# A two-layer image network on eight cores: 1/rms of a chunk kept in the PSUM bank of its sum of squares

## The chip, the cores and the metric

One Trainium2 chip, all eight cores. Every core computes two images of the sixteen by itself; the cores exchange nothing. The time is the device time of the slowest core in microseconds, the median of several runs.

## The reference

Two layers, each `x + f(gn(x))` on images of 256 channels by 64 x 64 pixels (4096 columns). The change touches the first layer alone, and of it the RMS norm over the channels at its start:

```python
def rmsnorm(x, g):
    inv = jax.lax.rsqrt(jnp.sum(x * x, axis=1, keepdims=True) + 1e-12)
    return x * inv * (g * x.shape[1] ** 0.5)[None, :, None, None]
...
xn = rmsnorm(x, g_norm)
qkv = jnp.einsum('bchw,oc->bohw', xn, W_qkv)
...
q = jax.nn.softmax(q, axis=-2)
k = jax.nn.softmax(k, axis=-1)
context = jnp.einsum('bhdn,bhen->bhde', k, v)
out = jnp.einsum('bhde,bhdn->bhen', context, q) * SCALE
...
x = x + _L0_conv_ref(_gn(x), ...)
x = x + _L1_conv_ref(_gn(x), ...)
```

The second layer (depthwise convolution, linear attention, projection) takes most of the time and is left as it is.

## The kernel before

Channels lie on the 128 partitions, two halves (k = 0, 1) of 128 channels each. The first layer works on eight chunks (c = 0 to 7) of 512 columns. Each engine runs its own list in order, written out in the code, and the engines wait for each other on semaphores.

The life of a chunk c in the first layer:
- GpSimd makes the group-normalised chunk (`affine`, L603) in one of four buffers HBA; ScalarE squares it (L832); GpSimd adds the two halves of the squares (L643).
- TensorE sums over the partitions with a matrix of ones: `total`, L1404, a matmul in 32 bits that shows as two passes, into PSUM bank TBANK (bank 4). There is one such bank.
- ScalarE makes 1/rms of it in `rms`: Ln (L769) from the bank into a buffer INVA in SBUF, which has two slots, then Exp with scale -0.5 (L771) in place in that slot.
- VectorE multiplies the chunk by it, 128x1024 with 1/rms spread over both halves (L1328, "the multiply"). s_xn counts these multiplies, s_ln the Ln, s_inv the Exp.
- The product is split into two 16-bit parts: the upper by ScalarE (L814, L819), the lower ("lower half") by VectorE (L1264) or GpSimd (L627). In the first image VectorE makes all the lower halves, in the second only those of chunks 0 and 1.
- TensorE projects: keys (`project_k`, L1423), V rows and Q rows (`project_rows`, L1436, 24 matmuls each). VectorE takes the maxima of the keys (L1283), ScalarE their exponentials; TensorE turns these (`turn_k`), VectorE copies them out (L1313) and TensorE multiplies them with V (`context`, L1458). Of Q VectorE takes the maxima of each row and head (L1297, "the row maxima"), subtracts them (L1301); ScalarE takes the exponentials (L738), VectorE sums and scales (L1316, L1318, L1320), TensorE turns them (`turn_q`).

The chunk loop staggers this. One turn c of it, with what it works on:
- TensorE, `chunk0(img, c)`: `turn_k` of c-4, `turn_q` of c-5, `project_k` of c-2, `total` of c+1, V rows of c-2, `context` of c-4, Q rows of c-2.
- VectorE, `chunk0(img, c)`: key maxima of c-3, the sum over the context of c-5, row maxima and subtraction of c-3, copy, sum and scaling of c-4, the multiply of c, and (first image) the lower half of c-1.
- ScalarE, `normalise(img, c)`: exponentials of keys and copy of V of c-3, Ln and Exp of c, the upper half of c-1, the exponentials of Q of c-3, squares of c+2.
- GpSimd, `prepare(img, c)`: `affine` of c+1, in the second image the lower half of c-1, the sum of squares of c+2; in the first image also products of convolution weights for the second layer (L614, L622), which run on behind the loop.

`total` of chunk c+1 may overwrite the bank only when nobody needs chunk c's sum there any more:

```python
def total(sums, img, c, bank, ready, signal, used, ring):

    pe.wait_ge(ready, img * NC + c + 1)
    if c >= ring:
        pe.wait_ge(used, img * NC + c + 1 - ring)
    MM_(PS[:, bank, :], ones, sums[:, c % 2, :], start=True, stop=True).then_inc(signal, 1)
```

with `used` = s_ln and `ring` = 1: it waits until the Ln of chunk c has read the bank. The first turns of the second image (`total` of its chunks 0 and 1, the multiply of its chunk 0) are written into the last output chunks of the first image's second layer (`finish`), between its output products (L1670) and VectorE's updates of X (L1248). After the loop the output of the attention is made in 4-product steps from L1741 on, the first layer is added to X, and the second layer follows.

Of the kernel before, what the change touches and what calls it, by code (L numbers as in the profile page):

```python
# [22 lines left out]
ALU, ACT = mybir.AluOpType, mybir.ActivationFunctionType  # L23
# [5 lines left out]
P = 128  # L29
KT = CH // P  # L30
C = 512
NC = N // C
# [69 lines left out]
def bc(ap, shape):  # L102
    return ap.broadcast_to(shape)


def two_layers(nc, x, cst, w0t, vecs, woutt, w1t, pwp, dwp, wpd, wpa, out):

    ctx = ExitStack()
    with ctx:
# [62 lines left out]

        flat = QKV[:, :, :, :, :, :].rearrange("p a b c d e -> p (a b c d e)").bitcast(F32)
        SQA = flat[:, 0:4 * C].rearrange("p (s k n) -> p s k n", s=2, k=KT)
        SQSA, INVA, EK = (flat[:, j * C:(j + 2) * C].rearrange("p (s n) -> p s n", s=2) for j in (4, 6, 8))
        HBA = flat[:, 10 * C:10 * C + NH * KT * C].rearrange("p (s k n) -> p s k n", s=NH, k=KT)
        QS = flat[:, 2 * TY * RB * (NB + 1) * WP // 3:2 * TY * RB * (NB + 1) * WP // 3 + N]
        EKT = KTb
# [52 lines left out]
        def const(j):  # L231

            return CO[:, CSC + j:CSC + j + 1]
# [36 lines left out]
        s_sqs = sem("s_sqs")  # L270
# [471 lines left out]
        def _(act):  # L742
# [21 lines left out]
            def rms(buf, c, img, bank, ready, ln, inv, used, uses, shift):  # L764

                act.wait_ge(ready, img * NC + c + 1)
                if c >= 2:
                    act.wait_ge(used, uses * (img * NC + c - 1))
                act.activation(buf[:, c % 2, :], PS[:, bank, :], ACT.Ln, bias=const(E_RMS)).then_inc(ln, 1)  # L769
                act.wait_ge(ln, img * NC + c + 1)  # L770
                act.activation(buf[:, c % 2, :], buf[:, c % 2, :], ACT.Exp, scale=-0.5, bias=const(shift)).then_inc(inv, 1)  # L771
# [31 lines left out]
            def normalise(img, c):  # L803

                if img == 0 and c == SPLIT_W1:
                    act.wait_ge(s_w1c, 1)
                    for q in range(PAIRS):
                        for k in range(KT):
                            act.activation(spread_half(q, 0, k), spread(q, k), ACT.Copy, scale=WSC[:, 1:2]).then_inc(s_w1h, 1)
                if 0 <= c - 3 < NC:  # L810
                    attend0(act, img, c - 3)
                if c == 1:
                    act.wait_ge(s_xn, img * NC + c)
                    act.activation(XN[:, c - 1, 0, :, :], HBA[:, (c - 1) % NH, :, :], ACT.Copy).then_inc(s_hi, 1)  # L814
                if 0 <= c < NC:
                    rms(INVA, c, img, TBANK, s_ss, s_ln, s_inv, s_xn, 1, L_XS0)
                if 1 < c <= NC:
                    act.wait_ge(s_xn, img * NC + c)
                    act.activation(XN[:, c - 1, 0, :, :], HBA[:, (c - 1) % NH, :, :], ACT.Copy).then_inc(s_hi, 1)  # L819
                if 0 <= c - 3 < NC:  # L820
                    exp_q(act, img, c - 3)
                if 0 <= c - 5 < NC:
                    act.wait_ge(s_qt, img * NC + c - 4)
                    act.activation(QS[:, (c - 5) * C:(c - 4) * C], PS[:, 6, :], ACT.Copy).then_inc(s_qs, 1)
                if img == 0:
                    for m in HIGH_STEPS.get(c, ()):
                        conv_high(m)
                if c + 2 < NC:
                    if c + 2 >= 2:
                        act.wait_ge(s_sqs, img * NC + c + 1)  # L830
                    for k in range(KT):
                        act.activation(SQA[:, c % 2, k, :], RAW[:, c + 2, k, :], ACT.Square, scale=RS[:, k:k + 1],  # L832
                                       bias=NBI[:, k:k + 1]).then_inc(s_sq, 1)
# [112 lines left out]
        def _(dve):  # L946
# [330 lines left out]
            def chunk0(img, c):  # L1277

                d = c - 3
                if 0 <= d < NC:  # L1280
                    done = img * NC + d + 1
                    dve.wait_ge(s_kp, done)
                    V.tensor_reduce(KMX[:, d:d + 1], PS[:, KBANK + d % 2, :], AX, ALU.max).then_inc(s_kmx, 1)  # L1283
                    dve.wait_ge(s_kmx, done)
                    if d == 0:
                        V.tensor_scalar(KNB[:, 0:1], KMX[:, 0:1], NKS[:, 0:1], None, ALU.mult).then_inc(s_kb, 1)
                    else:
                        dve.wait_ge(s_kb, done - 1)
                        V.tensor_scalar(KNB[:, d:d + 1], KMX[:, d:d + 1], NKS[:, 0:1], KNB[:, d - 1:d], ALU.mult,
                                        ALU.min).then_inc(s_kb, 1)  # L1290
                if 0 <= c - 5 < NC:
                    accumulate(img, c - 5)
                if 0 <= d < NC:
                    done = img * NC + d + 1
                    qv = PS[:, QBANK, :].rearrange("p (j h d) -> p j h d", j=4, d=D0)
                    dve.wait_ge(s_qp, img * NC + d + 1)
                    V.tensor_reduce(QX[:, d % 2, :, :], qv, AX, ALU.max).then_inc(s_qmx, 1)  # L1297
                    dve.wait_ge(s_qmx, img * NC + d + 1)
                    if d >= 2:
                        dve.wait_ge(s_qt, img * NC + d - 1)  # L1300
                    V.tensor_tensor(QM[:, d % 2, :].rearrange("p (j h d) -> p j h d", j=4, d=D0), qv,  # L1301
                                    bc(QX[:, d % 2, :, :].rearrange("p j (h o) -> p j h o", o=1), [P, 4, HEADS0, D0]),
                                    ALU.subtract).then_inc(s_qsub, 1)
                if img == 0 and c == SPLIT_W1:
                    scale_taps()
                    for q in range(PAIRS):
                        split_w1(q)
                d = c - 4
                if 0 <= d < NC:
                    dve.wait_ge(s_ket, img * NC + d + 1)  # L1310
                    if d >= 2:
                        dve.wait_ge(s_ctx, img * NC + d - 1)
                    V.tensor_copy(EKT[:, d % 2, :, :].rearrange("p j m -> p (j m)"), PS[:, KTBANK, :]).then_inc(s_ekt, 1)  # L1313
                    qm = QM[:, d % 2, :].rearrange("p (j h d) -> p j h d", j=4, d=D0)
                    dve.wait_ge(s_qe, img * NC + d + 1)
                    V.tensor_reduce(QSM[:, d % 2, :, :], qm, AX, ALU.add).then_inc(s_qsum, 1)  # L1316
                    dve.wait_ge(s_qsum, img * NC + d + 1)
                    V.reciprocal(QR[:, d % 2, :, :], QSM[:, d % 2, :, :]).then_inc(s_qr, 1)  # L1318
                    dve.wait_ge(s_qr, img * NC + d + 1)
                    V.tensor_tensor(qm, qm, bc(QR[:, d % 2, :, :].rearrange("p j (h o) -> p j h o", o=1), [P, 4, HEADS0, D0]),  # L1320
                                    ALU.mult).then_inc(s_qn, 1)
                if c == 1:
                    low0(img, 0)
                if c < NC:
                    hb = HBA[:, c % NH, :, :]
                    dve.wait_ge(s_h, img * 2 * NC + 2 * c + 2)
                    dve.wait_ge(s_inv, img * NC + c + 1)
                    V.tensor_tensor(hb, hb, bc(INVA[:, c % 2:c % 2 + 1, :], [P, KT, C]), ALU.mult).then_inc(s_xn, 1)  # L1328
                if c == 2 or (3 <= c <= NC and img == 0):
                    low0(img, c - 1)  # L1330
                if img == 0 and c == 0:
                    across(1, 4, 2)
                if img == 0 and c == 2:
                    scale_weights()
# [54 lines left out]
        def _(pe):  # L1389
# [9 lines left out]
# [6 lines that stand above are left out]
# [273 lines left out]
            def chunk0(img, c):  # L1678

                d, e = c - 2, c - 4  # L1680
                if 0 <= e < NC:
                    turn_k(img, e)
                if 0 <= c - 5 < NC:
                    turn_q(img, c - 5)
                if 0 <= d < NC:
                    project_k(img, d)
                if c + 1 < NC:
                    total(SQSA, img, c + 1, TBANK, s_sqs, s_ss, s_ln, 1)
                if 0 <= d < NC:
                    project_rows(img, d, VBANK, 2 * HID, s_vc, s_vp)  # L1690
                if 0 <= e < NC:
                    context(img, e)
                if 0 <= d < NC:
                    project_rows(img, d, QBANK, 0, s_qsub, s_qp)
# [116 lines left out]
```

## Time and profile before

| | |
|---|---|
| median of three runs | 921.62 us |
| profiled execution, first to last instruction on the slowest core (its span) | 910.1 us |
| spans of the eight cores | 899.6 to 910.1 us |
| TensorE, VectorE, ScalarE, GpSimd busy | 84%, 75%, 50%, 35% of the span |
| first layer, chunk loop of the first image | about 30 to 109 us |
| first layer, chunk loop of the second image | about 476 to 546 us |
| the multiply (L1328), 16 of them | 24.3 us of VectorE |

The span counts from the first instruction to the last of the core; the time of a run has some 11.5 us more around it. The profile shows one execution, whose own time stands nowhere but in its span. Busy shares are means over stages with different limits, so the chunk loops are read by themselves, from the timeline and the chain of work that ended last. A row of a timeline gives the start, the length, the engine, the line, what is written from what, and in brackets the idle time before it and what ended that.

### The profile page before, as it was taken

How to read it: one execution, taken by the hardware profiler on the slowest of the kernel's cores; microseconds unless marked ns; L12 is line 12 of the kernel's file. 1: busy time of each engine (PE TensorE's matmuls, PEld its weight loads, DVE VectorE, ACT ScalarE, POOL GpSimd, SP SyncE). 2: the span in 40 equal slices, each digit the busy share in tenths (PEclk: the TensorE clock that was granted, in tenths of full speed). 3: DMA queues.
4: the chain of work that ended last, by engine and by line, in shares of the span. 5: the costliest groups of instructions: out<-in, count | busy, mean ns of one | idle time of the engine just before them, and what ended most of it. 6: DMA issues, size and time to landing. Idle time of an engine off the chain costs nothing.

```text
span 910.1 us, 27155 instructions; the slowest of 8 cores (899.6 to 910.1 us)
## 1 busy us (share of the span) xinstructions
PE 765.5 (84%) x11810; PEld 447.8 (49%) x11810; DVE 680.0 (75%) x1068; ACT 458.1 (50%) x714; POOL 317.6 (35%) x331
## 2 busy tenths in 40 slices
PE   0588694998998999898798979489999799989986
PEld 0256442464545646444465754246544464645444
DVE  4899668767777756699778984876767785678786
ACT  0687593635456443124568747454443644422562
POOL 0769967300144200014259705760013440001432
PEclk9999796999999999999899989799999999999999
DMA  8142440026642022784138100002555200266416
GB/s 253 53 129 49 99 146 0 7 70 147 147 115 61 1 47 66 204 229 124 36 107 244 46 2 0 1 1 68 121 138 147 71 1 2 68 142 160 113 37 183
DMA packets 58181, 82.72 MB, mean 91 GB/s; under 512 B 6864, under 2 KB 35280, under 8 KB 57040
## 3 DMA queue, kind: packets, MB, share of 16 engines
q1 hardware_dynamic: 58064, 80.99, 33.4%
q8 instruction: 94, 1.54, 0.7%
q14 instruction: 23, 0.19, 0.1%
HBM read 31.06 MB, written 13.11 MB: 49 GB/s over the span
## 4 chain that ended last, share of the span: by engine, by line
PE 58%; DVE 24%; issue 7%; ACT 4%; POOL 2%; DMA 2%; SPq 1%; DVEq 0%; POOLq 0%; ACTq 0%
PE PS L1643 15%; PE PS L1561 12%; DVE CT L1122 6%; PE PS L1670 4%; PE PS L1508 4%; PE PS L1741 3%; PE PS L1750 3%; PE PS L1585 2%; PE PS L1491 2%; PE PS L1475 2%; PE PS L1436 2%; DVE ST L1030 2%; PE PS L1628 2%; PE PS L1518 2%; DMA XN<-in_x 1%
## 5 line engine op out<-in xcount | busy, mean ns | idle before, releaser
L1643 PE MATMUL PS<-CT,CW 64*32 64x512 f16 x5760 | 181.3, 384 | 19.6 <-issue 10.9
L702 POOL TENSOR_TENSOR OQ<-OQ,DN 128x512 f32<-128x512 f32 x24 | 32.5, 1352 | 384.9 <-ACT DN L904 384.9
L1122 DVE COPY CT<-CT 32x2176 f16<-32x2176 f16 x192 | 152.2, 793 | 10.4 <-DMA CT<-QKV 4.4
L1643 PEld LDWEIGHTS PS<-CT,CW 64*32 64x32 f16 x5760 | 81.2, 93 | 91.5 <-issue 37.6
L1561 PE MATMUL PS<-XN,W 128*128 128x512 f16 x528 | 115.3, 379 | 4.5 <-DVE QKV L1132 3.5
L1132 DVE SCALAR_TENSOR_TENSOR QKV<-PS,QKV 128x512 f16<-128x512 f32 x96 | 65.3, 690 | 48.4 <-ACT QKV L871 48.4
L871 ACT ACTIVATE QKV<-PS 128x512 f16<-128x512 f32 x96 | 56.9, 597 | 72.1 <-PE PS L1561 67.6
L1561 PEld LDWEIGHTS PS<-XN,W 128*128 128x128 f16 x528 | 51.0, 98 | 68.4 <-DVE QKV L1132 5.1
L897 ACT ACTIVATE KTb<-PS 128x512 f32<-128x512 f32 x32 | 19.1, 595 | 90.8 <-PE PS L1585 90.8
L715 POOL TENSOR_TENSOR QAL_SPLIT<-QA,QAH_SPLIT 128x512 fp32r<-128x512 f32 x28 | 39.7, 1419 | 67.2 <-ACT QAH_SPLIT L932 67.2
L1491 PE MATMUL PS<-QS_SPLIT,PD 128*128 128x512 f32 x192 | 55.2, 427 | 7.1 <-ACT QS_SPLIT L801 4.2
L1670 PE MATMUL PS<-QAH_SPLIT,PA 128*128 128x512 f32 x128 | 46.5, 446 | 10.9 <-DVE QAL_SPLIT L1237 10.6
L596 POOL TENSOR_TENSOR CT<-QKV 128x512 f32<-128x512 f16 x32 | 43.9, 1385 | 30.9 <-DVE QS_SPLIT L1101 18.3
L1248 DVE SCALAR_TENSOR_TENSOR X<-PS,VEC,X 128x512 f32<-128x512 f32 x64 | 45.0, 744 | 12.9 <-PE PS L1670 12.6
L1436 PE MATMUL PS<-W,XN 128*128 128x128 f16 x768 | 47.6, 219 | 5.2 <-ACT VTb L733 5.2
L1436 PEld LDWEIGHTS PS<-W,XN 128*128 128x128 f16 x768 | 43.9, 98 | 14.7 <-ACT VTb L733 7.6
L1491 PEld LDWEIGHTS PS<-QS_SPLIT,PD 128*128 128x128 f32 x192 | 35.5, 190 | 24.8 <-issue 9.4
L880 ACT ACTIVATE KTb<-PS,MX 124x512 f32<-124x512 f32 x36 | 24.7, 687 | 45.0 <-PE PS L1508 45.0
L1508 PE MATMUL PS<-I,QKV 128*124 128x128 f16 x576 | 40.1, 223 | 2.0 <-DVE QKV L1132 2.0
L1142 DVE TENSOR_SCALAR VTb<-PS,MX 124x512 f32<-124x512 f32 x36 | 27.0, 750 | 19.4 <-PE PS L1508 18.6
L643 POOL TENSOR_TENSOR QKV<-QKV 128x512 f32<-128x512 f32 x16 | 24.6, 1537 | 40.4 <-ACT QKV L832 39.4
L1508 PEld LDWEIGHTS PS<-I,QKV 128*124 128x124 f16 x576 | 35.6, 136 | 4.5 <-DVE QKV L1132 2.6
(179 smaller groups left out, 1537.7 us busy)
## 6 DMA issues: line engine op xcount, KB each, us to landing
CT<-QKV SPq DMA_DIRECT2D x192, 144.5 KB, 2.8
X<-in_x SPq DMA_DIRECT2D x4, 2048.0 KB, 11.6
QA<-OQ SPq DMA_DIRECT2D x64, 128.0 KB, 3.1
out_y<-X SPq DMA_DIRECT2D x16, 512.0 KB, 4.4
CW<-wc_split SPq DMA_DIRECT2D x48, 160.0 KB, 3.3
XN<-in_x SPq DMA_DIRECT2D x14, 512.0 KB, 6.3
WPA<-in_wpa SPq DMA_DIRECT2D x16, 128.0 KB, 3.2
wc_split<-CW SPq DMA_DIRECT2D x24, 80.0 KB, 1.8
```

Of the source, the lines that this page charges most:

```text
L596: pool.tensor_tensor(QF[:, c % QRING, :].rearrange("p (b w) -> p b w", w=W), padded(2, 0, HB8 * bh, HB8, t), padded(2, 1, HB8 * bh, HB8, t ...
L715: pool.tensor_tensor(QAL[:, d % 2, :], attended(d), QAH[:, d % 2, :].bitcast(F32), ALU.subtract).then_inc(s_fal, 1)
L871: act.activation(padded(ty, 0, HB8 * bh, HB8, t), PS[:, n % 4, :].rearrange("p (b w) -> p b w", w=W), ACT.Copy, scale=PROJ).then_inc(s_phi, 1)
L1122: V.tensor_copy(CT[to:to + 32, m, :, h, 0:NB * WP], CT[low:low + 32, m, :, h, WP:(NB + 1) * WP]).then_inc(s_cth, 1)
L1132: V.scalar_tensor_tensor(out=padded(ty, 1, HB8 * bh, HB8, t), in0=PS[:, n % 4, :].rearrange("p (b w) -> p b w", w=W), scalar=PROJ, in1=pad ...
L1248: V.scalar_tensor_tensor(out=xs, in0=PS[:, OBANK[d % 3] + k, :].rearrange("p (b w) -> p b w", w=W), scalar=VEC[:, 7, k:k + 1], in1=xs, op0 ...
L1436: last = MM_(PS[:, bank, j * P:(j + 1) * P], XN[:, d, b, k, j * P:(j + 1) * P], W0[:, a, k, o:o + HID], start=(i == 0), stop=(i == 3 * KT ...
L1491: last = MM_(PS[:, OBANK[d % 3] + k, :], PD[:, a, k * P:(k + 1) * P], QNS[:, b, d % 2, :], start=((a, b) == SPLIT[0]), stop=False)
L1508: last = MM_(PS[0:TP, DBANK[u % 2] + ty, j * P:(j + 1) * P], stretch(ty, a, 4 * u + j), I16[:, :], start=(a == 0), stop=(a == 1))
L1561: last = MM_(PS[:, n % 4, :].rearrange("p (c b w) -> p c b w", c=NC // 2, w=W), W1[:, a, k, ty, :], half_rows(b, k, bh, t), start=(i == 0) ...
L1643: last = MM_(PS[32 * g:32 * g + 32, 2 * m + R, :].rearrange("p (b w) -> p b w", w=W), CW[64 * R:64 * R + 64, n % CWR, g % 2, a, dx, :], mv ...
L1670: last = MM_(PS[:, OBANK[e % 3] + k, :], PA[:, a, k * P:(k + 1) * P], (QAH, QAL)[b][:, e % 2, :], start=False, stop=((a, b) == SPLIT[-1]))
```

## The change

The buffer INVA is gone. ScalarE writes Ln back into the PSUM bank that holds the sum of squares, and Exp in place there too; VectorE's multiply takes its second operand from that bank. So the bank is in use until the multiply has read it, and `total` of the next chunk waits for s_xn, the multiply of the chunk before, instead of s_ln. The wait of `rms` for a free slot of INVA goes with the buffer. The order of instructions on each engine stays the same, in number too. `rms` itself stays for the output norm of the first layer.

```diff
-        SQSA, INVA, EK = (flat[:, j * C:(j + 2) * C].rearrange("p (s n) -> p s n", s=2) for j in (4, 6, 8))
+        SQSA, EK = (flat[:, j * C:(j + 2) * C].rearrange("p (s n) -> p s n", s=2) for j in (4, 8))
...
                 if 0 <= c < NC:
-                    rms(INVA, c, img, TBANK, s_ss, s_ln, s_inv, s_xn, 1, L_XS0)
+                    mean = PS[:, TBANK, :]
+                    act.wait_ge(s_ss, img * NC + c + 1)
+                    act.activation(mean, mean, ACT.Ln, bias=const(E_RMS)).then_inc(s_ln, 1)
+                    act.wait_ge(s_ln, img * NC + c + 1)
+                    act.activation(mean, mean, ACT.Exp, scale=-0.5, bias=const(L_XS0)).then_inc(s_inv, 1)
...
                     dve.wait_ge(s_inv, img * NC + c + 1)
-                    V.tensor_tensor(hb, hb, bc(INVA[:, c % 2:c % 2 + 1, :], [P, KT, C]), ALU.mult).then_inc(s_xn, 1)
+                    V.tensor_tensor(hb, hb, bc(PS[:, TBANK:TBANK + 1, :], [P, KT, C]), ALU.mult).then_inc(s_xn, 1)
...
                 if c + 1 < NC:
-                    total(SQSA, img, c + 1, TBANK, s_sqs, s_ss, s_ln, 1)
+                    total(SQSA, img, c + 1, TBANK, s_sqs, s_ss, s_xn, 1)
```

## Rows read from the trace of the kernel before

**Rows 1.** Busy time by stretch: stretch and length in us, each engine busy (instructions), granted clock.

```profile
52.30:81.60 29.30, 24.42 (x378) 18.07 (x376) 28.74 (x44) 23.34 (x38) 24.72 (x28) 1.00 0.36 107
...
53.00:58.00 5.00, 2.19 (x15) 1.02 (x13) 4.93 (x8) 2.32 (x5) 4.93 (x6) 1.00 0.59 180
...
102.00:104.50 2.50, 0.95 (x35) 0.58 (x33) 2.43 (x4) 1.22 (x2) 2.50 (x4) 0.59 0.39 93
```

**Rows 2.** The chain that ended last, 52 to 83 us, shares by line.

```profile
by line: issue 28.1%; DVE XN L1264 15.4%; DVE QKV L1328 10.6%; DVE KTb L1313 8.2%; DVE KMX L1283 7.9%; DVE KVM L1297 7.9%; DVE KVM L1316 7.8%; DVE QA L1301 4.7%; DVE KVM L1318 3.4%; DVE KNB L1289 2.2%; DVE X L1023 2.1%; DVE CX L1274 1.5%; D
```

**Rows 3.** Timeline of VectorE, first image: start, length, line, tiles, shapes, count.

```profile
59.45 1.22 DVE L1328 TENSOR_TENSOR QKV<-QKV 128x1024 f32<-128x1024 f32 x1
...
62.73 0.68 DVE L1297 TENSOR_REDUCE KVM<-PS 128x16 f32<-128x512 f32 x1
...
66.35 1.21 DVE L1328 TENSOR_TENSOR QKV<-QKV 128x1024 f32<-128x1024 f32 x1
...
73.21 2.43 DVE L1328 TENSOR_TENSOR QKV<-QKV 128x1024 f32<-128x1024 f32 x1
```

**Rows 4.** Timeline, first image: Ln on ScalarE, total and Q rows on TensorE.

```profile
71.07 0.68 ACT L769 ACTIVATE QKV<-PS,CO 128x512 f32<-128x512 f32 x1
...
71.90 1.10 PE L1404 MATMUL PS<-QKV,CO 128*128 128x512 f32 x2 [0.45 <-ACT QKV L769]
...
74.66 1.51 PE L1436 MATMUL PS<-W,XN 128*128 128x128 f16 x24
```

**Rows 5.** Single lines: durations ns min/median/max; the last two: busy us, mean ns | idle.

```profile
L769 ACT ACTIVATE QKV<-PS,CO x16: 666/682/689, 32.7 to 517.2; 128x512 f32<-128x512 f32 x16
L771 ACT ACTIVATE QKV<-QKV,CO x16: 721/722/723, 33.4 to 517.9; 128x512 f32<-128x512 f32 x16
L792 ACT ACTIVATE PS<-PS,CO x32: 630/644/665, 267.7 to 892.9; 128x512 f32<-128x512 f32 x32
L794 ACT ACTIVATE PS<-PS x32: 582/582/583, 268.4 to 893.6; 128x512 f32<-128x512 f32 x32
L1096 DVE TENSOR_TENSOR CT<-CT,PS x32: 671/687/689, 270.0 to 894.7; 128x512 f32<-128x512 f32 x32
L1320 DVE TENSOR_TENSOR QA<-QA,KVM x16: 691/803/2585, 58.4 to 541.1; 128x512 f32<-128x512 f32 x16
L1328 DVE TENSOR_TENSOR QKV<-QKV x16: 1211/1320/3158, 34.6 to 522.2; 128x1024 f32<-128x1024 f32 x16
...
L1328 DVE TENSOR_TENSOR QKV<-QKV 128x1024 f32<-128x1024 f32 x16 | 24.3, 1517 | 3.6 <-ACT QKV L771 3.5
...
L1320 DVE TENSOR_TENSOR QA<-QA,KVM 128x512 f32<-128x512 f32 x16 | 17.5, 1093 | 0.6
```

**Rows 6.** Timeline, start of the first image.

```profile
33.52 2.04 PE L1404 MATMUL PS<-QKV,CO 128*128 128x512 f32 x2 [0.87 <-ACT QKV L769]
...
34.65 1.22 DVE L1328 TENSOR_TENSOR QKV<-QKV 128x1024 f32<-128x1024 f32 x1
...
37.68 2.04 PE L1404 MATMUL PS<-QKV,CO 128*128 128x512 f32 x2 [1.90 <-ACT QKV L769]
...
47.29 0.69 DVE L1297 TENSOR_REDUCE KVM<-PS 128x16 f32<-128x512 f32 x1 [1.49 <-PE PS L1436]
```

**Rows 7.** Timeline, end of the first output stage and loop of the second image.

```profile
478.31 1.02 PE L1404 MATMUL PS<-QKV,CO 128*128 128x512 f32 x2
...
479.84 1.22 DVE L1328 TENSOR_TENSOR QKV<-QKV 128x1024 f32<-128x1024 f32 x1
...
480.97 1.40 DVE L1248 SCALAR_TENSOR_TENSOR X<-PS,VEC,X 128x512 f32<-128x512 f32 x2
...
482.92 1.10 PE L1404 MATMUL PS<-QKV,CO 128*128 128x512 f32 x2 [2.18 <-ACT QKV L769]
...
490.82 0.69 DVE L1297 TENSOR_REDUCE KVM<-PS 128x16 f32<-128x512 f32 x1 [0.83 <-PE PS L1436]
...
516.57 0.69 DVE L1297 TENSOR_REDUCE KVM<-PS 128x16 f32<-128x512 f32 x1 [0.71 <-PE PS L1436]
```

## The prediction

> **What bounds the kernel now.** I read the page first, then the clock of the cores, then the chain that ended last, and last the timeline of the two stretches in which the changed lines run: 24 to 109 us (first image) and 475 to 546 us (second). Outside them nothing is touched. In the loop of the first image VectorE is busy 28.74 of 29.30 us and TensorE 24.42 [rows 1], and the chain that ended last runs there almost wholly through VectorE: its lines and "issue" (here the time between two VectorE instructions) stand ahead of all else [rows 2]. So a turn of the chunk loop lasts as long as VectorE's list: 6.90 us from the multiply (L1328) at 59.45 to the one at 66.35, then 6.86 to 73.21 [rows 3]. In the second image GpSimd makes most lower halves, and the turns are shorter: the row maxima of Q (L1297) start at 490.82 in turn 3 and at 516.57 in turn 7, 6.44 us a turn [rows 7].
>
> **What VectorE and TensorE give each other in a turn.** TensorE's turn c does, in this order, the keys of chunk c-2, the sum of squares total(c+1), V rows of c-2, context, Q rows of c-2. VectorE's turn c+1 can't begin its row maxima before those Q rows are done, and ends in the multiply of chunk c+1. From the start of total to the end of the Q rows, V rows and context between them, TensorE takes 71.90 to 74.66 + 1.51 = 76.17: 4.27 us [rows 4]. From the row maxima at 62.73 to the end of the multiply at 66.35 + 1.21 = 67.56 VectorE takes 4.83 us [rows 3]. Today these two overlap: total waits only for the Ln of the chunk before, and at 71.90 it starts 3.7 us ahead of the end of that chunk's multiply (73.21 + 2.43 = 75.64).
>
> **The change, part by part.**
> *The new wait.* total(c+1) now waits for the multiply of chunk c (s_xn in place of s_ln). Behind it on TensorE's queue stand V rows, context and Q rows, and VectorE's next row maxima wait for the Q rows. This closes a ring: multiply, hand-off, total to Q rows, hand-off, row maxima to multiply. The hand-off into total takes some 0.15 us (Ln ends at 71.07 + 0.68 = 71.75, total starts at 71.90 [rows 4]), the other I take as 0.05. The ring is 4.27 + 4.83 + 0.20 = 9.3 us against 6.9. Seen from VectorE: between the end of a multiply (59.45 + 1.22 = 60.67) and the row maxima (62.73) it has 2.06 us of other work, which is all that covers the wait [rows 3]; TensorE needs 0.15 + 4.27 = 4.42. Uncovered are 2.36 us a turn in the first image, and some 1.9 where no context is due yet (an estimate).
> total(4) to total(7) gate the Q rows of chunks 1 to 4, so four turns in each image pay this, the first of them without context. total(1) to total(3) belong to the starts.
> *Start of the first image.* total(1) began at 33.52 and must now wait for the multiply, 34.65 + 1.22 = 35.87, so it runs from 36.0 for 2.04 us to 38.0 [rows 6]. Behind it TensorE has the turning of the weight maxima; VectorE waits for that, and then has lower half 0 (as wide as the multiply, 1.2) and the multiply of chunk 1 (1.2). With about 1.0 us for the small steps of the maxima (an estimate, between 0.5 and 1.5) that multiply ends at about 41.3, and total(2) starts at 41.4 in place of 37.68 [rows 6]. From there to the row maxima at 47.29 TensorE works its list nearly without a gap, so they move by the same 3.7.
> First image: 3.7 + 1.9 + 3 x 2.36 = 12.7.
> *Start of the second image.* total(1) of the new image stands among the last output products of the old one. It ran at 478.31 and now waits for the multiply that ends at 479.84 + 1.22 = 481.06: 2.85 later with its hand-off [rows 7]. The last products and VectorE's last update (480.97 to 482.37) move with it, to 485.2. Behind the update come lower half 0 and the multiply of chunk 1, 1.2 each, and only then total(2): 487.6 against 482.92, 4.7 later. In the next link Ln and Exp are shorter (below), so the row maxima move by 4.5.
> From row maxima to row maxima the first turn is 2 x 0.7 + 1.21 + 0.2 + 3.8 = 6.6 us, and three more take 9.2 each, 34.2 in all; before they were 516.57 - 490.82 = 25.75 [rows 7]. That adds 8.4. The last turn holds the slowest L1320 of all, 2.58 us beside GpSimd against 0.69 [rows 5]; whether it meets GpSimd again is open, so half of these 1.9 is given back. Second image: 4.5 + 8.4 - 0.9 = 12.0.
> *The multiply reads PSUM.* A product of 128x1024 with one PSUM operand does not stand in the trace. The nearest is L1096, 128x512 with a PSUM operand: 671 to 689 ns, always; L1320, with both operands in SBUF, is 691 at its fastest and 2585 at its slowest, the multiply itself 1211 to 3158 [rows 5]. Width for width PSUM costs the same, and the long tail goes. Bounds: 1.21 and twice 0.689 = 1.38 us; I take 1.21, as the two narrow forms are equal at their fastest. On the path of the first image the multiply at 73.21 gives back 2.43 - 1.21 = 1.2, another one some 0.3: -1.5. In the second image this is already in the 9.2.
> A rule that speaks against this: the Trainium skill, "VectorE: DVE Perf Modes", section on the TRN2 errata, gives VectorE a fixed 120 cycles with a PSUM source and 58 with an SBUF source. By it each multiply would be some 0.06 us longer and the sum 0.6 us higher (an estimate from that page); L1096 against L1320 does not show it.
> *Ln and Exp in place.* The same pair stands elsewhere: Ln 644 ns and Exp 582 from PSUM to PSUM, against 682 and 722 [rows 5], 0.18 us a chunk. In the ring ScalarE is ready before VectorE reaches the multiply, so it counts only at the starts, where it is in the numbers above.
> **Sum.** 12.7 - 1.5 + 12.0 = 23.2 us. The profiled execution has a span of 910.1 us; with the 11.5 around it that is the median of the runs, 921.6. So 933.3 as span, 944.8 as time. Bounds: multiplies of 1.38 add 1.7 (ten on the path); other collisions of VectorE with GpSimd may add in each of the eight ring turns the 0.4 us by which L1320's mean (1093 ns) stands above its fastest [rows 5], 3.2, or vanish in all sixteen L1320, -6.4.
>
> **Rivals.**
> *Collisions fall away.* VectorE and GpSimd meet less when VectorE stands idle 2.4 us a turn and the multiply takes no part. For it: the tails of L1328 and L1320 [rows 5]. Against it: GpSimd's list is as long as before. With -6.4, and 2 us because GpSimd's extra work of the first image would end sooner against VectorE's tail: 936.
> *The clock falls.* The loop stretch of rows 1 is four turns, so TensorE has 24.42 / 4 = 6.1 us of work a turn and would stand idle some 3 us in each ring turn. In the loop's tail, at 102 to 104.5, it was busy 0.95 of 2.5 us and the granted clock was 0.59, between the levels of 2.4 and 1.2 GHz; but at 53 to 58 it was busy 2.19 of 5.0 and kept 1.00 [rows 1]. If four of the eight ring turns ran at 1.2 GHz, total to Q rows would take 1.85 times as long (2.04 against 1.10 for total [rows 4, 6]), 3.6 us a turn: 959.
> The Trainium skill, "TensorE: Matmul & The Clock Gate", section on HAM oscillation, says that idle gaps between groups of matmuls put the clock back to half, and that this is paid again in each round. By that rule this rival would be the forecast; the stretch at 53 to 58 us speaks against it.
> *The wait is hidden (the other side).* If the Q rows were done before VectorE wants them, the wait would cost nothing, and what the multiply's tail takes would be all: 16 x (1517 - 1211) ns = 4.9 [rows 5], so 917. It decides where TensorE's 4.42 us fit into the 2.06 that cover them; they are too long by more than half.
>
> **How the numbers follow.** Forecast 0.67 at 944.8, its own range 938 to 951; collisions 0.20 at 936; clock 0.10 at 959; hidden 0.03 at 917. About 2% (18.4 us, to 940.0) is what a measurement of this kernel can tell from no change. Slower by more: six sevenths of the forecast (0.58), a tenth of the collisions (0.02) and the clock (0.10): 0.70. Faster by over 2%: 0.01, the end of the hidden case. The rest, 0.29, lies within. The range, 931 to 958, leaves out the hidden case, the low end of the collisions and the upper half of the clock case.
>
> **What would show it.** Right: total waits 2 to 3 us in every ring turn for VectorE's multiply, and the row maxima wait for the Q rows; ring turns of 9.2 to 9.3 us in both images; the multiply at 1.21 us without a tail; Ln 0.64 and Exp 0.58; all later stages as long as now. Wrong: turns near 7 us with no such wait (hidden), a granted clock under 1.00 inside the ring turns (clock), a multiply well over 1.4 us, or a delay that a later stage takes up.

## The result and the profile after

The changed kernel takes 952.62 us (median of six runs, 948.00 to 965.69), the kernel before 921.35 (909.47 to 935.62): slower, by a ratio of 1.0384 [1.0303, 1.0465]. Disturbed runs count in both medians and not in the ratio. The profiled execution took 950.76 us with a span of 948.7 on core 0.

The forecast of 944.8 had the sign and the place, and its range, 931 to 958, holds the time. In spans, however, the change cost 948.7 - 910.1 = 38.6 us, where the sum said 23.2. Two errors pulled against each other: the 11.5 us that the prediction set around the span are 950.76 - 948.7 = 2.1 us here, so the base was some 9 us too high, and the cost was 15 us too low. That the time falls into the range is in part luck.

Where the time went, by the start of the first output product behind the loop (L1745, before L1741), as a mean over the eight cores: it starts at 129.23 us in the first image, before at 108.28 (+20.95). From there to the same product of the second image it is 453.53 us, before 434.63 (+18.9). On core 0 the rest of the span is 364.2 us, on the core shown of before 364.1: behind the second loop nothing moved. (Lines from Ln on have numbers higher by 4 or more: Ln is L818, Exp L820, and behind them a line is 4 higher than before.)

The stretches of the first image's ring turns, from multiply to multiply; beside them a gap of TensorE (74.10 to 77.07) and the total behind it (77.07 to 79.10) (columns as in [rows 1]):

```profile
64.70:75.71 11.01, 8.02 (x96) 5.71 (x96) 7.61 (x12) 6.59 (x11) 5.43 (x7) 0.85 0.00 1
...
74.10:77.07 2.97, 0.00 (x0) 0.03 (x1) 2.90 (x6) 2.76 (x5) 0.12 (x1) 0.84 0.00 0
75.71:91.92 16.21, 9.16 (x96) 6.73 (x96) 10.97 (x12) 6.82 (x11) 14.51 (x22) 0.72 0.24 57
77.07:79.10 2.03, 2.03 (x4) 0.81 (x5) 1.86 (x3) 0.09 (x1) 2.03 (x1) 0.50 0.05 12
...
91.92:102.97 11.05, 9.69 (x152) 7.52 (x152) 6.91 (x13) 5.66 (x9) 0.18 (x1) 0.79 0.04 10
```

VectorE, busy 28.74 of 29.30 us before [rows 1], now is busy 7.61 of 11.01: it waits. The turns, 6.9 us before [rows 3], are 11.0, 16.2 and 11.05. In the stretch in which TensorE idles ahead of total (74.10 to 77.07) the granted clock leaves 1.00, and while total runs it is 0.50, the 1.2 GHz level.

The chain that ended last, 54 to 105 us, shares by line, against [rows 2]:

```profile
by line: PE PS L1440 28.6%; issue 16.7%; PE PS L1408 16.0%; DVE QKV L1332 12.0%; DVE KTb L1317 5.0%; DVE KVM L1320 4.7%; DVE QA L1305 3.0%; PE PS L1462 2.7%; PE PS L1416 2.7%; PE PS L1451 2.6%; DVE XN L1268 2.4%; DVE KVM L1322 2.1%; DVE KVM
```

Before it ran through VectorE's list. Now total (L1408) and the V and Q rows (L1440) hold 44.6% of it, and the multiply hands over to them: the ring.

The timeline of that stretch, VectorE, TensorE and GpSimd, against [rows 3, 4]:

```profile
64.70 1.21 DVE L1332 TENSOR_TENSOR QKV<-QKV,PS 128x1024 f32<-128x1024 f32 x1
66.06 2.05 PE L1408 MATMUL PS<-QKV,CO 128*128 128x512 f32 x2 [3.20 <-DVE QKV L1332]
...
71.95 0.69 DVE L1301 TENSOR_REDUCE KVM<-PS 128x16 f32<-128x512 f32 x1 [1.21 <-PE PS L1440]
...
75.71 1.21 DVE L1332 TENSOR_TENSOR QKV<-QKV,PS 128x1024 f32<-128x1024 f32 x1
77.07 2.05 PE L1408 MATMUL PS<-QKV,CO 128*128 128x512 f32 x2 [2.98 <-DVE QKV L1332]
78.91 2.77 PE L1440 MATMUL PS<-W,XN 128*128 128x128 f16 x24
...
86.72 1.71 POOL L614 TENSOR_TENSOR X<-X 128x160 f32<-128x160 f32 x4
87.25 4.75 DVE L1324 TENSOR_TENSOR QA<-QA,KVM 128x512 f32<-128x512 f32 x1
88.39 1.40 POOL L622 TENSOR_TENSOR OK<-X,OK 128x640 f16<-128x640 f32 x1
89.74 1.71 POOL L614 TENSOR_TENSOR X<-X 128x160 f32<-128x160 f32 x4
...
91.92 1.21 DVE L1332 TENSOR_TENSOR QKV<-QKV,PS 128x1024 f32<-128x1024 f32 x1
93.28 2.04 PE L1408 MATMUL PS<-QKV,CO 128*128 128x512 f32 x2 [7.05 <-DVE QKV L1332]
...
102.79 1.53 POOL L622 TENSOR_TENSOR DN<-X,DN 128x640 f16<-128x640 f32 x1 [11.34 <-ACT DN L755]
...
102.97 1.21 DVE L1332 TENSOR_TENSOR QKV<-QKV,PS 128x1024 f32<-128x1024 f32 x1
```

Three things stand here. Each total waits about 3 us for the multiply, and the row maxima (L1301) wait for the Q rows, as the ring says. Total then takes 2.05 us where it took 1.10, and V rows 2.77 where they took 1.50. And one scaling product, L1324 at 87.25, lasts 4.75 us in place of 0.69: it ends 0.55 us after the last of GpSimd's products, which run without a gap up to 91.45. The multiply behind it is late, and the next total waits 7.05.

Single lines, against [rows 5], with one row of those that waited for the multiply:

```profile
L1332 DVE TENSOR_TENSOR QKV<-QKV,PS x16: 1202/1210/1222, 34.0 to 560.7; 128x1024 f32<-128x1024 f32 x16
...
  PE PS L1408: 41.3, 12
...
L818 ACT ACTIVATE PS<-PS,CO x16: 640/654/662, 32.1 to 555.7; 128x512 f32<-128x512 f32 x16
L820 ACT ACTIVATE PS<-PS,CO x16: 662/662/662, 32.7 to 556.3; 128x512 f32<-128x512 f32 x16
L1324 DVE TENSOR_TENSOR QA<-QA,KVM x16: 691/937/4755, 64.1 to 579.5; 128x512 f32<-128x512 f32 x16
```

The multiply is 1.21 us and has no tail, as costed. Ln and Exp together take 1.32 us, before 1.40: a gain of 0.09 us where 0.18 was expected: this Exp takes 662 ns and not the 582 of its model L794, whose row shows no second operand.

The second image, against [rows 7]:

```profile
497.60 1.21 DVE L1332 TENSOR_TENSOR QKV<-QKV,PS 128x1024 f32<-128x1024 f32 x1
...
503.09 1.41 DVE L1252 SCALAR_TENSOR_TENSOR X<-PS,VEC,X 128x512 f32<-128x512 f32 x2 [4.28 <-PE PS L1674]
...
507.13 2.04 PE L1408 MATMUL PS<-QKV,CO 128*128 128x512 f32 x2 [4.08 <-DVE QKV L1332]
...
516.34 0.69 DVE L1301 TENSOR_REDUCE KVM<-PS 128x16 f32<-128x512 f32 x1 [2.47 <-PE PS L1440]
...
522.85 0.69 DVE L1301 TENSOR_REDUCE KVM<-PS 128x16 f32<-128x512 f32 x1 [3.05 <-PE PS L1440]
...
528.45 2.05 PE L1408 MATMUL PS<-QKV,CO 128*128 128x512 f32 x2 [3.90 <-DVE QKV L1332]
...
535.13 0.69 DVE L1301 TENSOR_REDUCE KVM<-PS 128x16 f32<-128x512 f32 x1 [1.21 <-PE PS L1440]
...
540.73 2.04 PE L1408 MATMUL PS<-QKV,CO 128*128 128x512 f32 x2 [3.46 <-DVE QKV L1332]
...
552.10 1.10 PE L1408 MATMUL PS<-QKV,CO 128*128 128x512 f32 x2 [3.46 <-DVE QKV L1332]
...
556.41 0.69 DVE L1301 TENSOR_REDUCE KVM<-PS 128x16 f32<-128x512 f32 x1 [1.15 <-PE PS L1440]
```

The first turn, 516.34 to 522.85, is 6.5 us, as forecast (6.6). The three that follow take 33.6 us where 27.6 were forecast, and the totals at 528.45 and 540.73 are again twice as long. The one at 552.10 is not: it waited as long as the one before it and took 1.10 us.

### The profile page after: what moved, and what is told of

The parts are those of the page before. It is cut to its first block, busy times and chain, and to the rows that moved or that the text cites. A ratio compares the mean times of both kernels' runs of the same rounds, so it can differ in the third digit from the quotient of the medians.

```text
span 948.7 us, 27143 instructions; the slowest of 8 cores (938.9 to 948.7 us)
## 1 busy us (share of the span) xinstructions
PE 780.3 (82%) x11810; PEld 456.1 (48%) x11810; DVE 675.2 (71%) x1068; ACT 459.4 (48%) x714; POOL 301.1 (32%) x331
## 4 chain that ended last, share of the span: by engine, by line
PE 63%; DVE 19%; issue 7%; ACT 4%; DMA 3%; SPq 2%; POOL 1%; DVEq 0%; ACTq 0%; POOLq 0%
PE PS L1647 15%; PE PS L1565 11%; PE PS L1674 4%; PE PS L1440 4%; PE PS L1512 4%; DVE CT L1126 3%; PE PS L1745 3%; PE PS L1408 3%; PE PS L1589 2%; PE PS L1495 2%; PE PS L1754 2%; PE PS L1479 2%; PE PS L1632 2%; DVE QKV L1332 2%; PE PS L1522 2%
## 5 line engine op out<-in xcount | busy, mean ns | idle before, releaser
L1126 DVE COPY CT<-CT 32x2176 f16<-32x2176 f16 x192 | 149.0, 776 | 11.5 <-DMA CT<-QKV 5.9
L1408 PE MATMUL PS<-QKV,CO 128*128 128x512 f32 x32 | 28.0, 972 | 48.9 <-DVE QKV L1332 41.3
L1674 PE MATMUL PS<-QAH_SPLIT,PA 128*128 128x512 f32 x128 | 48.5, 463 | 11.6 <-DVE QAL_SPLIT L1241 11.4
L1440 PEld LDWEIGHTS PS<-W,XN 128*128 128x128 f16 x768 | 49.6, 106 | 15.1 <-issue 9.9
L1440 PE MATMUL PS<-W,XN 128*128 128x128 f16 x768 | 53.2, 232 | 2.3 <-ACT VTb L733 2.3
## 6 DMA issues: line engine op xcount, KB each, us to landing
X<-in_x SPq DMA_DIRECT2D x4, 2048.0 KB, 11.2
```

Source lines behind the costliest of these rows:

```text
L1126: V.tensor_copy(CT[to:to + 32, m, :, h, 0:NB * WP], CT[low:low + 32, m, :, h, WP:(NB + 1) * WP]).then_inc(s_cth, 1)
L1440: last = MM_(PS[:, bank, j * P:(j + 1) * P], XN[:, d, b, k, j * P:(j + 1) * P], W0[:, a, k, o:o + HID], start=(i == 0), stop=(i == 3 * KT ...
L1674: last = MM_(PS[:, OBANK[e % 3] + k, :], PA[:, a, k * P:(k + 1) * P], (QAH, QAL)[b][:, e % 2, :], start=False, stop=((a, b) == SPLIT[-1]))
```

## The experiments

**The wait alone.** The kernel before with one word changed.

```diff
-                    total(SQSA, img, c + 1, TBANK, s_sqs, s_ss, s_ln, 1)
+                    total(SQSA, img, c + 1, TBANK, s_sqs, s_ss, s_xn, 1)
```

> The kernel before, its buffer INVA in SBUF kept, and only the wait of total changed from s_ln to s_xn. Theory (the new wait closes the ring and is the whole loss): as slow as the changed kernel or a little slower, since the multiply still meets GpSimd on SBUF: 950 to 962 us, ratio to the kernel before 1.03 to 1.045, and total waits for the multiply in every ring turn. Rival (Ln, Exp or the multiply are dearer in PSUM, or the bank is contended): close to the kernel before, 918 to 926, ratio under 1.01.

Measured: 954.19 us, ratio 1.0443 [1.0377, 1.0509]. Output products start at 130.29 us (mean of the cores) and, in the second image, 456.9 us later; L1320 reaches 4.7 to 6.0 us on every core. The wait alone makes the whole loss.

**Total behind the Q rows.** The changed kernel, and as a control the kernel before, with `total` moved to the end of TensorE's turn, so that nothing ready stands behind it.

```diff
-                if c + 1 < NC:
-                    total(SQSA, img, c + 1, TBANK, s_sqs, s_ss, s_xn, 1)
                 if 0 <= d:
...
+                if c + 1 < NC:
+                    total(SQSA, img, c + 1, TBANK, s_sqs, s_ss, s_xn, 1)
```

> The changed kernel with total of chunk c+1 moved on TensorE's queue from ahead of V rows to behind the Q rows of the same turn. The wait stays, but nothing that VectorE's row maxima need stands behind it. Theory of the queue behind the wait: the ring falls apart, turns of about 7 us as before the change, the second image's start keeps some 3 to 5 us: 915 to 928, ratio 0.995 to 1.01. Rival (PSUM operands or the one bank cost the time): stays at 945 or more.

> Control: the kernel before with the same move of total behind the Q rows. Theory: VectorE's list still sets the turn, ScalarE has time enough for Ln and Exp: within 1% of the kernel before, 915 to 928. If it is slower by more than that, the move itself delays the multiply, and what e2 gives must be read against this run. Rival (total early is needed): 930 or more.

Measured: changed, moved: 913.30 us, ratio 0.9973 [0.9939, 1.0006]. Control: 915.43 us, 1.0005 [0.9956, 1.0053]. In the loop the same wait costs nothing where no ready work is queued behind it: from the fourth to the eighth multiply it is 28.1 us, in the control 29.2 (core 0). The starts stay late, as there the next multiply itself waits for total, Ln and Exp: the first row maxima come 19.1 us behind the total of chunk 0 in the first image and 20.5 in the second, in the control 15.3 and 14.1 (means of the cores). The loops give part of it back. The output products start at 108.55 us, in the control at 107.05, and from there to the second image's it is 436.44 us against 433.48.

**A TensorE that does not idle.** The changed kernel with ten matmuls more a turn ahead of the waiting total, whose results are overwritten.

```diff
+                if 0 <= d and c + 1 < NC:
...
+                    for _ in range(10):
+                        MM_(PS[:, QBANK, :], W0[:, 0, 0, HID:2 * HID], XN[:, d, 0, 0, :], start=True, stop=True)
                 if c + 1 < NC:
                     total(SQSA, img, c + 1, TBANK, s_sqs, s_ss, s_xn, 1)
```

> The changed kernel with ten extra 128x512 matmuls per turn ahead of the waiting total, into the bank of the Q rows, whose content nobody reads (the Q rows overwrite it). They take 2.2 us at full clock, less than TensorE waits there. Theory that the fallen clock adds to the ring: granted clock 1.00 in the ring turns, total 1.10 in place of 2.05 us, ring turns near 9.3 us, and 8 to 14 us less than the changed kernel: 938 to 946. Rival (the clock does not matter, the ring alone costs): same as the changed kernel or some us slower, 950 to 956.

Measured: 965.85 us median, ratio 1.0396 [1.0309, 1.0482]: as a whole no faster. The profile says why. Core 1, a turn's stretch and timeline, then core 7:

```profile
65.58:75.01 9.43, 8.39 (x107) 5.72 (x106) 7.60 (x12) 6.02 (x11) 5.42 (x7) 1.00 0.01 3
...
66.94 1.10 PE L1408 MATMUL PS<-QKV,CO 128*128 128x512 f32 x2 [1.04 <-DVE QKV L1332]
...
76.37 1.10 PE L1408 MATMUL PS<-QKV,CO 128*128 128x512 f32 x2 [0.83 <-DVE QKV L1332]
...
83.83 0.99 DVE L1324 TENSOR_TENSOR QA<-QA,KVM 128x512 f32<-128x512 f32 x1
...
83.57 7.46 DVE L1324 TENSOR_TENSOR QA<-QA,KVM 128x512 f32<-128x512 f32 x1
...
88.78 1.70 POOL L614 TENSOR_TENSOR X<-X 128x160 f32<-128x160 f32 x4
...
90.95 1.21 DVE L1332 TENSOR_TENSOR QKV<-QKV,PS 128x1024 f32<-128x1024 f32 x1
```

With the clock at 1.00 total is back at 1.10 us and the turn is 9.43 us: the ring of 9.3. Where L1324 slipped in at once (cores 1, 4, 6) the first output product starts at 119.25, 119.96 and 120.74 us, 11.7 later than the mean of before where 11.2 was forecast, and those cores' spans are 930.2, 927.8 and 931.1 us; the forecast's span was 933.3. That nearness is in part chance: the added matmuls make the first start 1.9 us longer, and on these three cores the stretch between the two chunk loops is 7 us shorter than the mean of before, which no run explains. (On core 5 nothing is held either, but its fourth multiply is late, and the product starts at 123.41.) On cores 0, 2, 3 and 7 one L1324 is held for 7.46 us and the product starts at 127.7 to 129.3; the slowest core sets the time. So the clock is one loss and the held product a second one.

In the second image the ring is longer than forecast even at clock 1.00: on every core three of its turns take 9.9 us, where 9.2 was forecast. Two steps of VectorE's list make the difference (core 1):

```profile
518.83 0.69 DVE L1305 TENSOR_TENSOR QA<-PS,KVM 128x512 f32<-128x512 f32 x1 [0.26 <-PE PS L1416]
...
521.04 1.17 DVE L1324 TENSOR_TENSOR QA<-QA,KVM 128x512 f32<-128x512 f32 x1
```

The subtraction (L1305) waits 0.26 us for TensorE, and the scaling product (L1324) takes 1.17 us beside GpSimd, where its fastest is 0.69.

**GpSimd held back.** First with the added matmuls, then without: GpSimd's products of convolution weights wait at its turn 6 for the last multiply of the image. (ScalarE's steps that follow them are shifted by one in the table of its order.)

```diff
+                    if c == 6:
+                        pool.wait_ge(s_xn, NC)
                     conv_products(c - PREP)
```

> The changed kernel with the ten added matmuls a turn that keep TensorE's clock up (their result is overwritten), and GpSimd's run of convolution products held back at its turn 6 until all eight multiplies of the image are done. Theory (the long single L1324 of 4.7 to 7.5 us, and the 8 us by which the cores that have it are late, come from GpSimd's unbroken run of products): no L1324 in the first image over 2.6 us, ring turns of 9.3 to 9.4 us and the first output product at 118 to 121 us on every core. Rival (the stall comes from something else that the late loop meets, such as the added matmuls or DMAs): L1324 still reaches 4.7 us or more on half of the cores, and the first output product stays at 127 to 130 us there. The whole time decides nothing, as the convolution weights are ready later: 925 to 965 us.

> The changed kernel with GpSimd's convolution products held back at its turn 6 until all multiplies of the first image are done, and no added matmuls. Theory (clock and the long single L1324 are two separate losses of the ring turns): no L1324 over 2.6 us, the turn of 16.2 us comes down to the 10.3 to 11.1 us of its neighbours, total still takes 2.05 us in the ring turns; from the fourth to the eighth multiply 43 to 44 us in place of 48 to 50, against 37.7 to 38.7 us with the added matmuls and the hold together. Rival (the stall is only a consequence of the low clock): the turn stays over 14 us.

Measured with the matmuls: 963.02 us, 1.0315 [1.0234, 1.0396]; without: 953.24 in one run. The scaling product over its sixteen (with the matmuls, core 0) and the chain's lines from 98 to 128 us (core 1); then without the matmuls, core 0, a turn's stretch, the product in it and GpSimd's release:

```profile
L1326 DVE TENSOR_TENSOR QA<-QA,KVM x16: 691/873/2290, 69.9 to 572.4; 128x512 f32<-128x512 f32 x16
...
by line: POOL X L614 46.7%; POOL CW L622 15.1%; POOL OK L622 12.3%; POOL DN L622 4.6%; PE PS L1752 4.1%; DVE QKV L1334 4.1%; PE PS L1743 4.0%; issue 3.0%; ACT CW L757 2.5%; DVE OV L1356 1.6%; ACT QKV L830 1.6%; DVE KVM L1324 0.9%; DVE QA L1
```

```profile
77.20:89.36 12.16, 9.18 (x96) 6.75 (x96) 6.91 (x12) 6.82 (x11) 6.77 (x8) 0.72 0.12 28
...
88.75 0.69 DVE L1326 TENSOR_TENSOR QA<-QA,KVM 128x512 f32<-128x512 f32 x1
...
101.70 2.62 POOL L614 TENSOR_TENSOR X<-X 128x160 f32<-128x160 f32 x4 [16.49 <-DVE QKV L1334]
```

No scaling product is longer than 2.3 us on any core, and in the kernel with the matmuls the ring turns after the first are 9.43 us on core 1: the hold of L1324 comes from GpSimd's unbroken run. Without the matmuls the turn of 16.2 us falls to 12.2, its product takes 0.69, and the clock of the turn stays at 0.72: the low clock needs no held product, and its price is left alone. From the fourth to the eighth multiply it is 44.6 us on this core, in the changed kernel 48.6. With the matmuls it is 37.01 us on core 6 (a turn of 8.7, without context, and three of 9.43), where all four turns keep 1.00: the difference of 7.6 us is what the low clock takes from the first image's ring. Three expectations failed: 43 to 44 us for the four turns (41.5 to 45.0 on the eight cores), 10.3 to 11.1 for the turn of 12.2, and above all the first output product, which stays at 122.9 to 127.5 us with the matmuls, where 118 to 121 was expected, and at 124.4 to 129.3 without them. The chain shows what took over: 78.7% of it is GpSimd's own list, released only at 100 us, which ScalarE's last copies wait behind. GpSimd's work has to be done somewhere.

**The starts alone.** The kernel before, in which `total` waits for the multiply only for chunks 1 to 3.

```diff
-                    total(SQSA, img, c + 1, TBANK, s_sqs, s_ss, s_ln, 1)
+                    total(SQSA, img, c + 1, TBANK, s_sqs, s_ss, s_xn if c < 3 else s_ln, 1)
```

> The kernel before with its buffers and operands, but total of chunks 1 to 3 of each image waits for the multiply of the chunk before (s_xn in place of s_ln); total of chunks 4 to 7 waits for the Ln as before. By the forecast's terms the starts alone cost 3.7 us in the first image and 4.5 in the second, and the ring turns nothing: first output product some 3 to 4 us later than before (111 to 112), second image's another 4 to 5; 925 to 929 us on the scale of 921. Rival (a late start is taken up by the loop behind it, where VectorE's list is the bound, so that all of the loss lies in the ring turns): under 2 us a start, 918 to 923 us.

Measured: 930.18 us, 1.0137 [1.0024, 1.025]. The first output product starts at 112.34 us as a mean (+4.1), and the stretch to the second lasts 441.8 us as a mean of cores 0 to 3, 6 and 7 (+7.2; cores 4 and 5, whose mean clock was 0.93, are left out). Read nearer to the start, from the total of chunk 0 to the first row maxima, it is 19.8 us in the first image and 22.6 in the second, before 16.0 and 15.0 (means of all cores): +3.8 and +7.6. The rival, that the loop takes a late start up, falls. The whole time, 1.4% more, stays within the 2% bound of this text.

**Two banks for the sums.** The changed kernel with its operands left in PSUM, but sums of even and odd chunks in banks 4 and 5, `total` waiting for the multiply two chunks back; V rows move to bank 3 and the keys share bank 2. The control is the kernel before with the keys in one bank.

```diff
-                    total(SQSA, img, c + 1, TBANK, s_sqs, s_ss, s_xn, 1)
+                    total(SQSA, img, c + 1, TBANK + (c + 1) % 2, s_sqs, s_ss, s_xn, 2)
```

> The changed kernel with its operands left in PSUM, but the sums of squares of even and odd chunks in two banks, so that total waits for the multiply two chunks back; to make room V rows move to another bank and the keys get one bank in place of two. Ring theory (all of the loss is the wait for the multiply of the chunk before): total waits under 0.5 us a turn for the multiply, turns of the first image near 6.9 us again, granted clock 1.00 in the loop, 910 to 922 us. Rival (Ln, Exp and the multiply cost more from PSUM, or collide there with TensorE's writes): turns stay over 8 us without a wait of total, 930 us or more. Second rival (the single bank of the keys costs): the keys of a chunk then wait for the exponentials of the chunk before, and the kernel with that edit alone, run beside it, shows the same time.

> Control: the kernel before, with the keys in one bank in place of two and V rows in another bank, and nothing else. Both theories: 915 to 925 us; the exponentials of the keys of chunk c-3 stand early on ScalarE, so the projection of chunk c-2 should wait little for them. Whatever it costs is to be taken off the run with two banks for the sums: that run less this one is the price of the operands in PSUM, by the ring theory -5 to 0 us (the multiply's tail gone), by its rival +10 or more.

> The kernel with two banks for the sums of squares once more, unchanged, against the kernel before in five rounds, as a version that may beat both kernels. Theory: without the ring the operands in PSUM give back the multiply's tail, 4 to 8 us: ratio 0.990 to 0.996. Rival (they give nothing): ratio 0.997 to 1.003.

Measured: the first time 927.53 us with runs from 907.22 to 950.13, too far apart for a ratio; once more 909.01 us, ratio 0.9909 [0.9853, 0.9965]. Control: 925.75 us, 0.9949 [0.9867, 1.0031]. In the profile of the repeat no total waits for a multiply:

```profile
L1332 DVE TENSOR_TENSOR QKV<-QKV,PS x16: 1206/1212/1221, 34.5 to 515.9; 128x1024 f32<-128x1024 f32 x16
L1408 PE MATMUL PS<-QKV,CO x32: 590/592/1222, 30.4 to 508.4; 128*128 128x512 f32 x32
...
  POOL QKV L643: 13.7, 7
```

The last line is what total waited for longest, GpSimd's sum of squares. The first output product is where it was before (108.30 us), and the stretch to the second is 430.04 us, 4.8 less than the control's 434.83. That is the operands in PSUM by themselves: a gain, as large as the multiply's tail in the second image, where the eight multiplies take 9.7 us and in the control 14.5 (means of the cores). By its interval this kernel is some 0.9% faster than the kernel before, less than the 2% bound of this text; the control's interval overlaps with it.

**Both totals late.** As the second experiment, and in the second image's start the total of chunk 1 behind the last output products of the old image.

```diff
-                    if e == NC - 2 and last_pair(img, pair):
+                    if e >= NC - 2 and last_pair(img, pair):
...
-                        chunk0(img + 1, -1)
+                        chunk0(img + 1, e + 1 - NC)
...
-                    if e == NC - 1 and last_pair(img, pair):
-                        chunk0(img + 1, 0)
```

> The changed kernel with total moved behind the Q rows in the chunk loop, and the second image's total of chunk 1 moved behind the last output products of the old image, so that no wait for a multiply stands ahead of work that is ready. Theory: the last update of X is back near its time of the kernel before, 2 to 3 us are won over the run with the move in the loop alone: about 911 us, ratio 0.990 to 0.998. Rival (the later total only moves the same wait to the start of the second image's loop): no difference, ratio 0.995 to 1.002.

Measured: 912.49 us, 0.9922 [0.9873, 0.997]. The stretch to the second output product is 432.63 us, 3.8 less than with the loop's total moved alone, where 2 to 3 were expected; the first image, in which nothing differs, is 1.1 later. The second image's start, from the total of chunk 0 to the first row maxima, is 16.2 us and with the loop's total alone 20.5: that one total did hold finished output back. The whole times of the two don't differ beyond their intervals.

## Why the prediction came out as it did

By its own terms, in us. Where no core is named, the figures are means over the eight cores.

| term | forecast | measured | read from |
|---|---|---|---|
| start, first image | 3.7 | 4.1 | the starts alone, first output product |
| ring turns, first image, less tails | 7.5 | 7.7 | four turns at clock 1.00, nothing held (GpSimd held back, core 6): 37.01 against 29.27 |
| end of the first loop | 0 | -2.2 | last multiply to output product, 25.08 against 27.31 (cores 0 and 5) |
| start, second image | 4.5 | 7.3 | total of its chunk 0 to the first row maxima, 22.27 against 14.97 |
| loop, second image | 7.5 | 9.0 | first turn 6.5 and three of 9.9 at clock 1.00, 36.2 against 25.75; the last three 17.50 against 18.99 |
| clock, both images | 0 | 7.5 + 4.7 | four turns 48.60 - 37.01, less the held product; 40.92 - 36.2 |
| held product | up to 3.2 | 4.1 | L1324, 4.75 - 0.69 |
| between the loops | 0 | -2.0 | output product to the second image's total of chunk 0, 362.67 against 364.69 |
| sum | 23.2 | 40.2 | by output products 20.95 + 18.9 = 39.9 |

The clock is what is left of a stretch when its other terms are taken off, so that the sum closes is no test of it. The test is the run with GpSimd held back: 7.6 us in the first image. What shortens the end of the first loop, and the 2.0 us between the loops, no run shows; over the other runs the latter stretch lies between 360.6 and 366.4 us.

*The new wait and the ring.* Right in mechanism: for the first image a turn of 9.3 us was forecast, and 9.43 stands where the clock is kept. For the second 9.2 was forecast, and 9.9 stands, as the scaling product and a wait for TensorE were put too low. The wait ends last in every ring turn, and moving total, or a second bank, takes the loss away.

*The starts.* Right in mechanism. The second one was sized too small by 2.8: the run with the starts alone shows it too, and in the changed kernel its total at 507.13 took 2.04 us where 1.10 was assumed. How much of the 2.8 is clock was not tried.

*The clock.* This step failed. It was a rival with a chance of 0.10 and at nothing in the sum, dismissed by the stretch at 53 to 58 us, which kept 1.00 though TensorE was busy 2.19 of 5.0 us [rows 1]. In place of nothing it took some 12 us. The timeline of the kernel before shows why that stretch could not decide it, with the gaps of TensorE there (the first two lines) and in the tail of the loop:

```profile
54.75 1.47 PE L1423 MATMUL PS<-XN,W 128*128 128x512 f16 x6 [1.13 <-DVE XN L1264]
...
57.91 1.10 PE L1404 MATMUL PS<-QKV,CO 128*128 128x512 f32 x2 [1.68 <-ACT QKV L769]
...
99.78 0.46 PE L1458 MATMUL PS<-VTb,KTb 128*32 128x33 f32 x32 [1.45 <-DVE KTb L1313]
...
101.63 0.66 PE L1412 MATMUL PS<-CO,QA 128*128 128x128 f32 x4 [0.80 <-DVE QA L1320]
```

After gaps of 1.13 and 1.68 us the clock kept 1.00; after gaps of 1.45 and 0.80 us, with 1.05 us of matmuls between them, it fell at 102 to 103 us. In the ring TensorE idles 2.97 us in one piece, more than in either row, so the row that kept 1.00 was no ground to put the clock at nothing. The length of a gap alone does not decide: in the second image of the changed kernel the gaps before 540.73 and 552.10 are 3.46 us both, and total took 2.04 us behind the first and 1.10 behind the second. On four of the eight cores one of these three turns took 9.9 us, as at full clock. What decides stays open; that filling the gap keeps the clock, the added matmuls show.

The rival's mechanism was as told. Its size, 3.6 us a turn, was too large and its number of turns, four, too small: in the first image all four turns pay on core 0, three of them 1.6 us and one 2.7. They pay no more, as the clock is back at 1.00 from 70.40 on in the turn that began at 64.70, so only total and most of the V rows pay there. The Trainium skill, "TensorE: Matmul & The Clock Gate", section on HAM oscillation, describes such a gap that puts the clock back anew in each round. The trace agrees in most turns, with 0.50 at 77.07 and 2.05 us for total, and not in the one at 552.10.

*Collisions.* The sign of the sum's bound was right for this one product and its size too small: 0.4 us a turn had been allowed from L1320's mean, and one product alone took 4.1 more. The rival in which collisions fall away is wrong: the scaling products together take 10.75 us in the first image, before 8.45, and 9.05 in the second, before 9.01 (means of the cores). What the forecast missed is that in the ring one of VectorE's products falls into a stretch in which GpSimd works without a gap.

*The operands.* The multiply's 1.21 us was right, and its operand in PSUM costs nothing there. The rule of the Trainium skill that spoke against it, in "VectorE: DVE Perf Modes", section on the TRN2 errata, is not borne out: 1210 ns from PSUM, 1211 at the fastest from SBUF [rows 5]. Of Ln and Exp in place the second was mis-sized, 0.66 us and not 0.58.

*The base.* The 11.5 us around the span were a median of other runs less this run's span. In the control with total moved it is 909.14 - 907.2 = 1.9, and in every run with both figures on record it is between 1.7 and 2.4. From 912 the forecast would have been some 935.

## What to carry to other kernels

When a buffer is kept longer, ask first which wait now holds it and what ready work stands behind that wait in the same queue: a wait that closes a ring of two engines costs every turn, and the same wait behind the ready work, or with a second buffer, costs the turns nothing. When a wait makes TensorE idle, price the clock in the sum, and do not dismiss it by one stretch that kept it: here equal gaps kept it once and lost it once. Add a cost to the profiled execution's own time, and do not take the distance of its span from another run's time for something that the program does.

## What the runs showed of the hardware

A product of VectorE with both operands in SBUF was held for 4.6 to 7.5 us in all (0.69 alone) while GpSimd worked without a gap through single instructions of 1.4 us and groups of four short ones (0.45 us each, 1.7 us in all). The Trainium skill, "SBUF — State Buffer", section "Who interferes with whom", says that a VectorE instruction with two SBUF inputs contends with a GpSimd instruction that reads SBUF for a shared pair of ports, and that this is an exclusive lock. The trace agrees that the one waits for the other, but here the loser did not get in between two of GpSimd's instructions: L1324 at 83.57 stood over the ends of a dozen and more of them, and was done 0.55 us after the last. On core 1 of the same run it did, and took 0.99. What decides that was not tried.

Ten matmuls a turn of no use, 2.32 us of TensorE, took 1.6 us off a ring turn of 11.0 in the first image. In the turns ahead of the ring they do cost: from the total of chunk 0 to the first row maxima it is 21.5 us in the first image and 23.8 in the second, without them 19.6 and 22.3 (means of the cores).

Equal gaps of TensorE, 3.46 us before the same matmul, left the granted clock at 1.00 in one turn and not in the turn before it (552.10 and 540.73 in the changed kernel).
